# Cross attention's subtractions and first-level maxima in two halves, and four looped stages written out

**Profile.** The page is one execution under the profiler, slowest core; times in us unless marked ns, Lnnn a source line. Parts: engine busy times, 40 slices in busy tenths (PEclk is TensorE's granted clock), DMA queues, the critical chain, the costliest instruction groups (busy, mean ns, idle before and its releaser), DMA issues. The chain is left out here.

```text
span 2838.1 us, 72779 instructions
## 1 busy us (share of the span) xinstructions
PE 2423.4 (85%) x32208; PEld 1723.0 (61%) x32208; DVE 1741.9 (61%) x2753; ACT 1049.3 (37%) x1558; POOL 719.0 (25%) x735
## 2 busy tenths in 40 slices
PE   4888898898887979988888886977779999998598
PEld 2555555565555545545555554543369988998487
DVE  4665655565654444459999995734866666764500
ACT  2444444444443211145555553122523333432211
POOL 6920000000000000012323234002066767763200
PEclk9999999999997889989999997988989999999699
DMA  2100001001000001133223311000000000000141
GB/s 76 41 22 30 32 21 41 22 21 41 22 2 24 0 29 39 33 91 102 71 71 86 91 53 51 0 0 23 13 3 4 4 4 4 4 4 2 60 150 42
DMA packets 23551, 101.48 MB, mean 36 GB/s; under 512 B 4824, under 2 KB 9837, under 8 KB 16494
## 3 DMA queue, kind: packets, MB, share of 16 engines
q1 hardware_dynamic: 23278, 97.31, 10.7%
HBM read 96.25 MB, written 1.05 MB: 34 GB/s over the span
## 5 line engine op out<-in xcount | busy, mean ns | idle before, releaser
L609 DVE TENSOR_TENSOR xa_probT<-psum,xa_minus_max_spread 128x2048 f32<-128x2048 f32 (+1 forms) x112 | 239.6, 2139 | 162.5 <-PE psum L353 162.1
L592 DVE TENSOR_REDUCE xa_minus_max_parts<-psum 128x4 f32<-128x1600 f32 (+1 forms) x128 | 233.9, 1827 | 163.9 <-PE psum L334 163.9
L522 ACT ACTIVATE xa_probT<-xa_probT,zero_column 128x2048 f32<-128x2048 f32 (+1 forms) x112 | 210.5, 1880 | 271.7 <-DVE xa_probT L609 271.7
L1982 POOL TENSOR_TENSOR pa_cT<-pa_mt_and_minus_qw,pa_levelT 128x512 f32<-128x512 f32 x160 | 200.7, 1273 | 127.3 <-DVE pa_mt_and_minus_qw L2241 126.0
L1264 POOL TENSOR_TENSOR tk_exp_all<-tk_exp_all,tk_exp_left 128x577 f32<-128x577 f32 x64 | 120.9, 1888 | 354.4 <-ACT tk_exp_left L1385 354.4
L2211 ACT ACTIVATE pa_x<-psum 128x256 f32<-128x256 f32 x256 | 98.4, 384 | 249.8 <-PE psum L2051 240.0
L701 POOL MEMSET la_v<- 128x512 f32 x1 | 0.5, 524 | 728.3 <-remote 728.3
L324 PE MATMUL psum<-xa_wv,xa_ctxT 64*128 64x256 f32 x1248 | 179.5, 395 | 3.3 <-ACT xa_v L515 2.2
L334 PE MATMUL psum<-xa_kT,xa_qb 32*128 32x400 f32 (+1 forms) x1024 | 124.6, 556 | 66.3 <-DVE xa_probT L609 45.2
L1432 DVE MAX8 tk_top<-tk_left 128x8 f32<-128x1601 f32 x96 | 175.1, 1824 | 4.1
L1434 DVE MATCH_REPLACE8 tk_left<-tk_top,tk_left 128x1601 f32<-128x1601 f32 x96 | 173.9, 1811 | 0.0
(11 more groups left out here) (461 smaller groups left out, 4681.6 us busy)
## 6 DMA issues: line engine op xcount, KB each, us to landing
xa_ctxT<-in_xa_ctx SPq DMA_DIRECT2D x16, 1344.0 KB, 5.8
tk_ctx<-in_ctx SPq DMA_DIRECT2D x16, 1248.0 KB, 5.5
tk_ctxT<-in_ctxT SPq DMA_DIRECT2D x16, 1200.8 KB
ec_w<-in_ec_w SPq DMA_DIRECT2D x16, 1024.0 KB, 6.7
m_gate_up<-in_m_gate_up SPq DMA_DIRECT2D x17, 256.0 KB, 2.6
m_down<-in_m_down SPq DMA_DIRECT2D x17, 128.0 KB, 2.4
ff_w<-in_ff_w SPq DMA_DIRECT2D x2, 1024.0 KB
x_resident<-in_x SPq DMA_DIRECT2D x1, 1024.0 KB, 4.8
```

What stands on the lines that cost most here:

```text
L522: a_(o, o, ACT.Exp, bias=core.zero[0:w]).then_inc(e_done, 1)
L592: v_.tensor_reduce(part[:, :, n // 4, n // 2 % 2 + 2 * (n % 2)], ps[:, 0:4, 0:z - a], AX.X, ALU.max, negate=True).then_inc(m_used, 1)
L609: v_.tensor_tensor(o[:, :, 0:chunks], got[:, :, 0:chunks], shift[0:w, h].rearrange("p j r n -> p (j r) n").unsqueeze(2).broadcast_to([w, 8 ...
L1982: g_.tensor_tensor(cT[:, (NL * b + n) % 2, gs], mt_of(b, gs), pair(levelT[:, n, :]), ALU.mult).then_inc(level_ready, 1)
```

**Timings so far.**

| | us |
|---|---|
| median of 3 runs | 2852.55 (2849.18 to 2859.38) |
| the profiled execution | 2840.49 |
| its span | 2838.1 |

**Reference program.**

```
x = x + L0_xattn(_layernorm(x), ctx_768, ...)   # softmax attention, 16 heads of 16, 1601 keys of 192 channels
x = x + L0_attn(_layernorm(x), ...)             # linear attention, layer norm, gate, relu
x = x + L0_ffn(_layernorm(x), ...)              # 16 experts of width 128, top 2, and a shared one
x = x + L1_xattn(_layernorm(x), ctx_768, ...)   # 4 heads, softmax over the 32 largest of 1601 scores, filter, ffn
x = x + L1_attn(_layernorm(x), ...)             # path attention
x = x + L1_ffn(_layernorm(x), ...)              # 8 experts, each takes its 16 best tokens of a batch
```

```
q, k, v = heads(x @ Wq + bq), heads(y @ Wk + bk), heads(y @ Wv + bv)
scores  = einsum('bhqd,bhkd->bhqk', q, k) / sqrt(16)
out     = einsum('bhqk,bhkd->bhqd', softmax(scores), v) @ Wo + bo
```

**Patch.** In cross attention `subtract` becomes two instructions of two banks each, each raising `sub_done`; `reduce` becomes two of two banks each, each with its own wait on `m_ps` and its own raise of `m_used`. `direct` becomes two pairs: the pair of banks 0 and 1 waits for the first half of what frees them, the pair of banks 2 and 3 for the second. `scores` still waits for both halves. All counts double.

In the four looped stages `first_then_loop` becomes `range`, on all engines, so every iteration is written out with constant counts; the carried waits (`plain`, `wait_plain`) become plain waits.

The core of the diff:

```diff
-            def direct(b, h, n):
+            def direct(b, h, n, freed):
 
                 r, (a, z) = n // 4, PARTS[n // 2 % 2 + 2 * (n % 2)]
                 pe.wait_ge(k_sb, 4 * b + n // 2 + 1)
-                for j in range(4):
+                for p, (sem_, count) in enumerate(freed):
+                    pe.wait_ge(sem_, count)
+                    direct_pair(h, r, a, z, p)
+
+            def direct_pair(h, r, a, z, p):
+
+                for j in (2 * p, 2 * p + 1):
                     mm = mmul(ps[:, j, 0:z - a], qb[quad[j], h, r, :, :].rearrange("p e t -> p (e t)"),
                               kT[quad[j], h, r, a:z], start=True, stop=True)
                 mm.then_inc(m_ps, 1)
...
             def last_maximum(b, h, y):
-                pe.wait_ge(m_used, MAXES * b + 7)
-                direct(b, h, 7)
+                direct(b, h, 7, [(m_used, 2 * (MAXES * b + 6) + p + 1) for p in range(2)])
...
-                    pe.wait_ge(sub_done, 7 * n + t + 1)
-                    direct(n + 1, 1 - h, t)
+                    direct(n + 1, 1 - h, t, [(sub_done, 2 * (7 * n + t) + p + 1) for p in range(2)])
...
-                dve.wait_ge(m_ps, MAXES * b + n + 1)
-                v_.tensor_reduce(part[:, :, n // 4, n // 2 % 2 + 2 * (n % 2)], ps[:, 0:4, 0:z - a], AX.X, ALU.max,
-                                 negate=True).then_inc(m_used, 1)
+                for p in range(2):
+                    two = slice(2 * p, 2 * p + 2)
+                    dve.wait_ge(m_ps, 2 * (MAXES * b + n) + p + 1)
+                    v_.tensor_reduce(part[:, two, n // 4, n // 2 % 2 + 2 * (n % 2)], ps[:, two, 0:z - a], AX.X, ALU.max,
+                                     negate=True).then_inc(m_used, 1)
...
-                got = ps[0:w, 0:4, :].rearrange("p j (r c n) -> p (j r) c n", r=2, c=2)
...
+                for p in range(2):
+                    two = slice(2 * p, 2 * p + 2)
+                    got = ps[0:w, two, :].rearrange("p j (r c n) -> p (j r) c n", r=2, c=2)
...
-            for i in first_then_loop(pe, PAIRS):
+            for i in range(PAIRS):
...
-            for i in first_then_loop(pe, E // 2):
+            for i in range(E // 2):
...
-            for i in first_then_loop(dve, TILES):
+            for i in range(TILES):
                 for u in range(4):
                     n = 4 * i + u
                     c = Chain(step, dve, STEPS * n)
-                    core.plain(dve, (s_sb, n + 1))
+                    dve.wait_ge(s_sb, n + 1)
...
                         c.step(nc.vector.max(best, src))
-                        c.wait_plain(core)
+                        c.wait()
                         c.step(nc.vector.match_replace(left[:, u % 2, :], best, src, TAKEN))
-                        c.wait_plain(core)
+                        c.wait()
```

More of the change, by code:

```diff
@@ L727, in finish_round @@
                 mm.then_inc(y_ps, 1)
-            for i in first_then_loop(pe, PAIRS):
-                first = isinstance(i, int)
+            for i in range(PAIRS):
+                first = i == 0
                 pe.wait_ge(xt_ready, i + 1)
@@ L810, in add @@
                 nc.vector.scalar_tensor_tensor(xt2, ps[:, 6, :], 0.0, xt2, ALU.max, ALU.add).then_inc(x_done, 1)
-            for i in first_then_loop(dve, PAIRS):
-                if not isinstance(i, int):
+            for i in range(PAIRS):
+                if i:
                     add(i - 1)
@@ L890, in _ @@
             load(sp, 0, 1)
-            for i in first_then_loop(sp, E // 2 - 1):
+            for i in range(E // 2 - 1):
                 sp.wait_ge(y_ps, 4 * (2 * i + 1))
@@ L958, in _ @@
             turn(0)
-            for i in first_then_loop(act, E // 2):
+            for i in range(E // 2):
                 turn(2 * i + 1)
@@ L1001, in _ @@
             turn(0, 0, E)
-            for i in first_then_loop(dve, E // 2):
+            for i in range(E // 2):
                 turn(2 * i + 1, 1, 2 * i)
@@ L1237, in _ @@
             load_turned(0, 0)
-            loads(0, first=True)
-            with sp.Fori(1, TILES - 1) as i:
-                loads(i)
-            loads(TILES - 1, last=True)
+            for i in range(TILES):
+                loads(i, first=i == 0, last=i == TILES - 1)
         @block.gpsimd
@@ L1272, in attention @@
                                         ALU.mult).then_inc(scale_ready, 1)
-            for i in first_then_loop(pool, TILES):
+            for i in range(TILES):
                 pool.wait_ge(s_ps, 4 * i)
@@ L1344, in weigh @@
                 mm.then_inc(f_ps, 1)
-            for i in first_then_loop(pe, TILES):
+            for i in range(TILES):
                 pe.wait_ge(qwt_ready, 2 * i + 2)
@@ L2501, in _ @@
                                 number[:, t // 4, :].unsqueeze(1).broadcast_to([P, E, P]), ALU.is_equal).then_inc(hot_ready, 1)
-            for e in first_then_loop(dve, E):
+            for e in range(E):
                 for m in range(2):
```

45 lines of the change are left out of this document (20 added, 25 removed).

**Outcome.** Run time went down by 1.4%.

The changed kernel takes 2809.01 us (median of 4 runs, 2807.22 to 2818.43) against 2850.86 us (2848.92 to 2859.38) of the kernel before on the same chip: ratio 0.9863, 95% interval 0.9834 to 0.9892. Two more sets of runs of the same change, each with its own runs of before, gave 0.9900 (0.9868 to 0.9933) and 0.9882 (0.9851 to 0.9913): a gain of 28 to 39 us. One of the twelve runs of the experiment loops_only took 5942 us, in a slow state, and is not in its ratio. The prediction had 12.6 us and a range that ended at 2825. The kernel is faster, and by more than the range allowed.

A forecast was written before the change was run, and what follows sets the result against it. TensorE was taken as nearly full in cross attention, VectorE alone as the bound in the search; cross attention -7.2 and search -5.4 gave -12.6 us, from the median 2852.55 to 2840, range 2825 to 2863.

The forecast's parts named there:

- value rounds: Cross attention rounds 3 to 5: pair 1 still needs the whole subtraction, so each round grows by 0.07 us.
- Rival (a): Half instructions at full price, no gain from back-to-back issue on VectorE: cross attention +1.8, total 2849 us; chance 0.12.
- Rival (b): Direct pairs run one after the other, value rounds +0.64 us each: total 2866 us; chance 0.10.
- Rival (c): PSUM banks collide: half 1 stretches while pair 0 writes banks 0 and 1, total 2901 us; chance 0.05.
- Key rounds: Cross attention rounds 0 and 2: scores start at 292.59 instead of 293.02, -0.43 us, twice a body.
- TensorE's own work: Key rounds: pair 1 and key thirds end at 292.59, later than the reduction's 292.11, so TensorE sets the scores.
- Round 1: Cross attention round 1: only the later pair 1 is left, +0.07 us.
- the turning fills the wait that goes: Round 1: turning of the output (0.44 us) stands where the second wait is, so no wait is saved.
- The end of a body: Round 6 and eighth direct group: pair 1 waits for both half reductions, keys and spread follow without a wait, +0.07 us.
- rival (d): TensorE's clock at bodies' ends: half-clock falls in all bodies or none, +15 or -10 us; 2825 or 2855; chance 0.15.
- The search: Top-32 search written out: loop edges -2.9, units -1.5, memsets -1, together -5.4 us.
- The +0.5 for the last body: Last body of cross attention: seven subtractions on the path, TensorE waiting for each, +0.5 us.

The follow-up runs named there:

- loops_only: The four looped stages written out, cross attention left as in the kernel before: 2838.6 us, ratio 0.9967 to before.
- after_again: The changed kernel run again word for word, for a second trace: 2812.86 us, ratio 0.9900 to the kernel before.

**Why the prediction was off.**

**The mechanism was right.** Its signs came: half subtractions 2.36 - 1.22 = 1.14 apart (1.13 forecast), pair 0 ahead of the subtraction's end, no wait ahead of the scores in rounds 0 and 2, value rounds longer by 0.05 (0.07 forecast), units of 15.21, no idle at edges. One did not: odd rounds 5, also value rounds, got 0.12 shorter. Rival (a) would have had the subtractions at 2.44; they take 2.36. The prediction hung this rival on the Trainium skill, VectorE: DVE Perf Modes, section "The DRAIN you can't avoid", but took only half of what stands there. That section says that the next op does not start until the pipe is empty, and also that a next op that is not held starts earlier. The trace agrees with the second: the second half starts 1.14 us behind the start of the first, which lasts 1.22. Rival (b) would have had value rounds 0.64 longer; they are 0.05 longer, and pair 1 runs beside pair 0. Rival (c) would have had half instructions stretch; the second halves take 1.214 us with pair 0 writing the neighbouring banks, the first ones 1.224 with nothing beside them in these banks.

**What failed is the sizes**, all on the side of a larger gain.

1. *Key rounds, -0.43 forecast, -0.50 measured.* The step "TensorE's own work: pair 1 at 290.09, the key thirds at +0.89, their 1.61" took the duration of the keys group, whose end is modelled, for the time until TensorE goes on. From start to start it is shorter: 288.14 - 286.59 = 1.55 in after. TensorE was so free 0.06 earlier in before as well, its wait for the reduction in the earlier trace rows was 0.56 and not 0.50, and less the 0.07 of the later pair 1 that is 0.49 of gain.
2. *Round 1, +0.07 forecast, -0.13 measured.* The step "the turning fills the wait that goes" read a missing bracket as a missing wait. The rows of before show one. The maxima end at 297.62 + 1.83 = 299.45, and the scores start 0.14 later, the same 0.14 as in round 0 (291.05 + 1.83 to 293.02):

```profile
297.62 1.83 DVE L592 TENSOR_REDUCE xa_minus_max_parts<-psum 128x4 f32<-128x1600 f32 x1 [1.08 <-PE psum L334]
...
299.59 1.17 PE L353 MATMUL psum<-xa_qb,xa_kT 32*128 32x128 f32 x32
```

The turning at 299.03 takes TensorE 0.36 us (294.21 to 294.57 after), so it was free at 299.39 and waited 0.20. That is 0.20 - 0.07 = 0.13 of gain. 
   Odd rounds 5 gained 0.12 where +0.07 was forecast, by the same error. In before the maxima end at 276.46 and the scores start 0.14 later:

```profile
274.63 1.83 DVE L592 TENSOR_REDUCE xa_minus_max_parts<-psum 128x4 f32<-128x1600 f32 x1 [1.08 <-PE psum L334]
...
276.60 0.67 PE L353 MATMUL psum<-xa_qb,xa_kT 32*65 32x128 f32 x16
```

   From the values behind `direct` to these scores it is 2.11 us before and 1.93 after, where TensorE sets it: a wait of 0.18. The end of a body gained 0.05 where +0.07 was forecast. In before the spread of the maxima stands 0.15 behind the last small reduction and 2.32 behind the start of the key projection, in after 2.22: it waited some 0.1 there, and the prediction read "without a wait".

Over the table of rounds a body gains 0.51 + 0.13 + 0.50 - 0.05 - 0.05 + 0.04 (round 5, mean of odd and even) + 0.05 = 1.13 us, and fifteen 16.9. Counted body by body it is 17.0 in the rounds and 0.9 in the ends, 17.9 in all (the first body has no turning in round 1 and gains 0.5 there), against 7.7 forecast. That is 10.2 of the missing microseconds.

3. *TensorE's clock* was rival (d), with even chances either way. The sign was not even: filling the wait ahead of the key projection made the falls rarer. Of the 21.7 us that the fifteen bodies lost, 17.9 are the above, 1.2 are the fifteenth end (12.15 to 10.98), and 2.7 come from 3 falls of the clock in place of 5. With one fall, as in after_again, these 2.7 would be 6.1. The prediction even named the cause ("fills part of the 1.32 us wait") and did not let it weigh.
4. *The search, -5.4 forecast.* From first to last unit -5.2. The memsets were put at -1 and cost 1.2, and edges with dispatch at -4.4 and cost 4.0. Outside the units the stage lost 1.7 more, nearly all between the last unit and the next stage (37.3 to 35.8 us), in loops_only as well; it was not forecast, since I read only VectorE's loop there.

Sum of what the traces show: -17.9 - 1.2 - 2.7 to -6.1 - 0.4 (from the last body to the next stage) - 6.9 = -29 to -33, and the runs show -28 to -39. The +0.5 for the last body can't be read off: from its first subtraction to its last it takes 22.6 us before and 23.3 after, but 21.8 to 24.2 over all profiles. Of the rest, a few us, I can say only that it is in no stage in every profile; linear attention's two lengths, 10 us apart, are larger than it.

5. *The range.* It took the bounds of the unknown costs from the surplus of VectorE (0.06 to 0.15) only and left TensorE's side as known to 0.01 us. An error of 0.07 in a number that counts 30 times, and of 0.2 in one that counts 15 times, is 5 us; each should have had a bound. The low end, 2825, was the clock rival alone, without any of the others going the same way.

The last step, shifting from the profiled execution (2840.5) to the median (2852.55), was harmless: other runs of before lie from 2836 to 2859, and the ratios say the same.

**What to carry to other kernels.**

Where two engines alternate on shared buffers, splitting only one side's instruction hands over early what nobody takes; count the chain with one side split, then with both (here 6.67 and 6.75 against 6.07 us, from 6.57). Read an engine's own time from start to start of neighbouring groups, and look for hidden waits by comparing a start with the end of what it depends on: the same small distance as at a place with a named wait is a wait, whether or not a bracket stands there. A gap ahead of a long TensorE group may cost the clock besides its own length; here, filled with half of the matmuls that were due anyway, it gave back 0.2 us an end and most of the falls. And look at which instruction carries the wait that ends last: on an instruction of its own ahead of the work it cost 0.05 to 0.09 us here.

**What the runs showed of the hardware.**

- A semaphore's wait between them doesn't keep the two pairs of row quarters from running beside each other: in value rounds the two pairs take 1.41 us together with the second held back, where one after the other they would take 1.9.
- Writing PSUM banks 0 and 1 from TensorE while VectorE reads banks 2 and 3 cost neither anything: half subtractions of 1.214 us with it and 1.224 without, and the two matmuls of a row quarter of pair 0 start 0.41 to 0.44 us apart, those of pair 1 0.44.
- A one-column memset of 59 ns that carries a wait costs VectorE 4 ns beside searches of 1.8 us.
- Of ends of a body with 1.3 to 1.5 us of idle TensorE ahead of the eighth `direct` and the key projection, 33 of 70 fell to half clock; of those with that gap partly filled, 18 of 112.
- A matmul group started 0.15 us behind the VectorE instruction that it waited for where that wait stood on a semaphore instruction ahead of the weight load, and 0.06 us where the load itself carried it. A VectorE instruction whose wait stood ahead of it started about 0.05 us later than one that carried it (0.11 instead of 0.06 behind the last scores, 0.12 instead of 0.07 behind the direct matmuls).
- VectorE instructions with a raise by 2 carried no wait of their own; those with a raise by 1 did.
